# Norms and finished weights of layer 0 in PSUM on VectorE, and a new order of work on ScalarE and GpSimd

## What was changed

The norms no longer overwrite the weight in SBUF but stand in four PSUM banks, and VectorE makes all four of them, from the delta in PSUM and the weight. The finished weight is made in those banks as well. ScalarE's list begins with the order of the slots, and then goes through masks, evictions and roundings in another order; it also rounds the fourth chunk of x, which GpSimd did. The load of the last two blocks' weight and scales goes to GpSimd's queue. TensorE no longer splits its first groups into high and low halves, and starts the first products of a block on the high weights alone. Four adapters of layer 1, and no longer six, are prepared ahead of the first tile.

```diff
-L0_ORDER = (("all", 0, 0), ("high", 0, 1), ("low", 0, 1), ("high", 0, 2), ("high", 1, 0), ("low", 0, 2),
-            ("low", 1, 0), ("all", 1, 1), ("all", 1, 2), ("all", 2, 0), ("all", 2, 1), ("all", 2, 2), ("all", 0, 3),
-            ("all", 1, 3), ("all", 2, 3), ("all", 3, 0), ("all", 3, 1), ("all", 3, 2), ("all", 3, 3))
+L0_ORDER = (("all", 0, 0), ("all", 0, 1), ("all", 1, 0), ("all", 1, 1), ("all", 0, 2), ("all", 1, 2),
+            ("all", 2, 0), ("all", 2, 1), ("all", 2, 2), ("all", 0, 3), ("all", 1, 3), ("all", 2, 3),
+            ("all", 3, 0), ("all", 3, 1), ("all", 3, 2), ("all", 3, 3))
-EYE_AFTER = {0: 6, 3: 7, **{a: a + 4 for a in range(4, NA - 4)}}
-LOW_AFTER = {3: 6, 6: 7, **{a: a + 1 for a in range(7, NA - 1)}}
+EYE_AFTER = {a: a + 4 for a in range(NA - 4)}
+LOW_AFTER = {a: a + 1 for a in range(3, NA - 1)}
-        norms = w0_sb
+        norms = (ps0[:, 1, :], ps_w[:, :], ps_n[:, 0, :], ps_n[:, 1, :])
...
@@ sync @@
-            gather(sp, 0, 0, 4, order_of(sp, 0, 0, 4))
-            load_scale(2, 2, K)
-            load_w0(2, 2, K)
-            gather(sp, 0, 4, CB, order_of(sp, 0, 4, CB))
+            gather(sp, 0, 0, CB, order_of(sp, 0, 0, CB))
...
@@ gpsimd @@
-            def normalise(m):
-                pool.wait_ge(w0_in[m], 16)
-                pool.wait_ge(delta_ready, m + 1)
-                g.tensor_tensor(norms[:, m, :], w0_sb[:, m, :], delta[:, m, :], ALU.add).then_inc(sum_ready, 1)
-                pool.wait_ge(inv_ready, m + 1)
-                pool.wait_ge(sum_ready, m + 1)
-                g.tensor_tensor(norms[:, m, :], norms[:, m, :], inv_scale[:, m, :], ALU.mult).then_inc(norm01_ready, 1)
...
+            first_q(0)
+            load_scale(pool, 2, 2, K)
+            load_w0(pool, 2, 2, K)
...
+            first_q(1)
+            first_q(2)
+            g.memset(x1[:, :, B * S:], 0.0)
+            delta_one(0)
+            first_q(3)
+            x_low(0)
+            x_low(1)
             delta_one(1)
...
@@ scalar @@
-            inverse(0, 0, 1)
             act.wait_ge(order_ps_ready, 1)
             activation(order_i[:, :], order_ps, ACT.Copy, bias=float(B)).then_inc(order_ready, 1)
...
+            scales_out(0, 0, 1)
...
             x_high(0)
+            w0_high(0)
             masks_of(1, 0, 2)
-            w0_high(0)
-            inverse(2, 2, K)
+            x_high(1)
             delta_out(2)
+            masks_of(1, 2, 4)
             delta_out(3)
-            x_high(1)
-            masks_of(1, 2, KEEP)
+            masks_of(1, 4, 6)
+            scales_out(2, 2, K)
+            masks_of(1, 6, KEEP)
             x1_out(0, 0)
...
+            w0_high(1)
+            masks_of(2, 0, 1)
+            x_high(2)
+            masks_of(2, 1, 4)
+            x1_out(1, 0)
             load_w(2)
-            masks_of(2, 4, KEEP)
-            x1_out(1, 0)
+            masks_of(2, 4, 6)
             x1_out(1, 1)
             load_w(3)
-            masks_of(3, 0, 1)
+            masks_of(2, 6, KEEP)
+            x1_out(0, 2)
             w0_high(2)
-            masks_of(3, 1, 4)
+            masks_of(3, 0, 3)
             x1_out(1, 2)
-            masks_of(3, 4, KEEP)
+            x_high(3)
+            masks_of(3, 3, 5)
             x1_out(2, 0)
+            masks_of(3, 5, KEEP)
...
@@ vector @@
             def normalise(m):
-                if m == 2:
-                    dve.wait_ge(w0_in[2], 16)
-                    dve.wait_ge(inv_ready, 3)
-                dve.wait_ge(delta_ready, m + 1)
-                link(v.tensor_tensor(norms[:, m, :], w0_sb[:, m, :], delta[:, m, :], ALU.add))
-                v.tensor_tensor(norms[:, m, :], norms[:, m, :], inv_scale[:, m, :],
-                                ALU.mult).then_inc(norm23_ready, 1)
+                dve.wait_ge(delta_ps, m + 1)
+                dve.wait_ge(w0_in[min(m, 2)], 16)
+                if m >= 1:
+                    dve.wait_ge(delta_ready, m + 1)
+                v.scalar_tensor_tensor(norms[m], deltas[m], 0.5, w0_sb[:, m, :], ALU.mult,
+                                       ALU.add).then_inc(sum_ready, 1)
+                dve.wait_ge(inv_ready, min(m + 1, 3))
+                dve.wait_ge(sum_ready, m + 1)
+                v.tensor_tensor(norms[m], norms[m], inv_scale[:, m, :], ALU.mult).then_inc(norm_ready, 1)

             def finish_block(m):
-                to, n = q[:, m, :], norms[:, m, :]
+                to, n = q[:, m, :], norms[m]
                 link(v.tensor_tensor(to, to, n, ALU.subtract))
-                link(v.tensor_tensor(to, to, n, ALU.add))
+                link(v.tensor_tensor(n, to, n, ALU.add))
                 dve.wait_ge(scale_ready, min(m + 1, 3))
-                link(v.tensor_tensor(to, to, scale[:, m, :], ALU.mult))
+                link(v.tensor_tensor(n, n, scale[:, m, :], ALU.mult))
                 dve.wait_ge(delta_eye, m + 1)
-                v.tensor_tensor(to, to, delta[:, m, :], ALU.add).then_inc(weff_ready, 1)
+                v.tensor_tensor(n, n, delta[:, m, :], ALU.add).then_inc(weff_ready, 1)
...
-            for m in range(1, K):
+            normalise(0)
+            for m in range(K):
                 start_block(m)
-                pick(m, 0, 1)
-                w0_low(m - 1)
-                if m == 1:
-                    lists()
-                pick(m, 1, 5)
-                if m < K - 1:
-                    normalise(m + 1)
-                pick(m, 5, KEEP)
+                pick(m, 0, KEEP)
                 further_steps(m)
                 finish_block(m)
+                if m < K - 1:
+                    normalise(m + 1)
+                if m == 0:
+                    lists()
+                w0_low(m)
...
-            for a in range(FIRST, MADE):
-                eye(a)
-            for a in range(FIRST, MADE):
-                w_low(a)
@@ tensor, layer0 @@
-                    pe.wait_ge(w0_ready, m + 1)
+                    pe.wait_ge(w0_hi_ready, m + 1)
...
+                    if n == 1:
+                        pe.wait_ge(w0_ready, m + 1)
```

More of the change, by code:

```diff
@@ L38 @@
 MASKS = 8
-MADE = 6
 WARM = 14
 PAD_SLOTS = 8
+POOL_CHUNKS = ()
+ACT_CHUNKS = (0, 1, 2, 3)
 PITCH = (B + PAD_SLOTS) * S
@@ L45 @@
 BIG = 1.0e38
-L0_ORDER = (("all", 0, 0), ("high", 0, 1), ("low", 0, 1), ("high", 0, 2), ("high", 1, 0), ("low", 0, 2),
-            ("low", 1, 0), ("all", 1, 1), ("all", 1, 2), ("all", 2, 0), ("all", 2, 1), ("all", 2, 2), ("all", 0, 3),
-            ("all", 1, 3), ("all", 2, 3), ("all", 3, 0), ("all", 3, 1), ("all", 3, 2), ("all", 3, 3))
+L0_ORDER = (("all", 0, 0), ("all", 0, 1), ("all", 1, 0), ("all", 1, 1), ("all", 0, 2), ("all", 1, 2),
+            ("all", 2, 0), ("all", 2, 1), ("all", 2, 2), ("all", 0, 3), ("all", 1, 3), ("all", 2, 3),
+            ("all", 3, 0), ("all", 3, 1), ("all", 3, 2), ("all", 3, 3))
 GROUPS = tuple(step[1:] for step in L0_ORDER if step[0] in ("all", "low"))
 assert sorted(GROUPS) == [(m, c) for m in range(K) for c in range(CHUNKS)]
-EYE_AFTER = {0: 6, 3: 7, **{a: a + 4 for a in range(4, NA - 4)}}
-LOW_AFTER = {3: 6, 6: 7, **{a: a + 1 for a in range(7, NA - 1)}}
-assert sorted(EYE_AFTER.values()) == sorted(LOW_AFTER.values()) == list(range(MADE, NA))
+EYE_AFTER = {a: a + 4 for a in range(NA - 4)}
+LOW_AFTER = {a: a + 1 for a in range(3, NA - 1)}
+assert sorted(EYE_AFTER.values()) == sorted(LOW_AFTER.values()) == list(range(FIRST, NA))
 def adapter_mlp(nc, x, codebook, ids, w0, scales, lora_a, lora_bt, w1, out):
@@ L216, in adapter_mlp @@
         delta_ready = sem("delta_ready")
+        delta_eye = sem("delta_eye")
         sum_ready = sem("sum_ready")
-        delta_eye = sem("delta_eye")
-        norm01_ready = sem("norm01_ready")
-        norm23_ready = sem("norm23_ready")
+        norm_ready = sem("norm_ready")
         last_val_ready = sem("last_val_ready")
@@ L230, in adapter_mlp @@
         x_hi_ready = sem("x_hi_ready")
-        x3_hi_ready = sem("x3_hi_ready")
+        x_hi_pool = sem("x_hi_pool")
         x_ready = sem("x_ready")
@@ L280, in order_of, with wait_x_high, load_scale, load_w0 @@
             return load_values(eng, order_i[0:1, c * CB + begin:c * CB + end], 0, B - 1)
+        def wait_x_high(eng, c):
+            if c in POOL_CHUNKS:
+                eng.wait_ge(x_hi_pool, POOL_CHUNKS.index(c) + 1)
+            else:
+                eng.wait_ge(x_hi_ready, ACT_CHUNKS.index(c) + 1)
         def count_tiles(eng):
             return eng.value_load(tiles_i[0:1, 0:1], min_val=B // TB, max_val=MAX_TILES)
-        def wait_norm(eng, m):
-            eng.wait_ge(norm01_ready if m < 2 else norm23_ready, m % 2 + 1)
+        def load_scale(eng, i, begin, end):
+            eng.dma_start(inv_scale[:, begin:end, :], scales[begin:end].rearrange("(a m) n -> a m n", a=1)
+                          .broadcast_to([P, end - begin, D])).then_inc(slog_in[i], 16)
+        def load_w0(eng, i, begin, end):
+            eng.dma_start(w0_sb[:, begin:end, :], w0[:, begin:end, :]).then_inc(w0_in[i], 16)
         block = ctx.enter_context(nc.Block())
```

(155 more changed lines are left out.)

## The computation

```python
# layer 0: x [64, 32, 512]; weight [512, 512]; codebook of 64 values; lora_A [64, 512], lora_B [512, 64]
lora_delta = lora_B @ lora_A * 0.5
cb = codebook / clip(max(abs(codebook)), 1e-8)
scale = exp(scale_log)                       # one per row and group of 128 columns
normalized = (weight + lora_delta) / scale
idx = searchsorted((cb[:-1] + cb[1:]) * 0.5, normalized, side='left')
quantized = cb[idx]
w = (quantized - normalized) + normalized
w_eff = w * scale + lora_delta
x = x + x @ w_eff.T
# layer 1: each of the 64 batches has one of 16 adapters
x = x + einsum('bsi,boi->bso', x, L1_weight[itok])
```

## Baseline

| what | us |
|---|---|
| median of 3 runs (lowest, highest) | 191.14 (190.42, 192.58) |
| profiled execution, its span | 190.76, 189.0 |
| TensorE matmuls busy | 134.7 (71%) |
| VectorE busy | 131.3 (69%) |
| ScalarE busy | 91.4 (48%) |
| GpSimd busy | 75.1 (40%) |
| mean granted TensorE clock | 0.882 of full |

### Profiler output for the unedited kernel

How to read it: one execution, slowest core, us unless ns; L and a number is a source line. 1 busy time by engine, 2 the same in 40 slices (tenths; PEclk the granted TensorE clock), 3 DMA queues, 4 the chain that set the end, 5 groups by cost and what they waited for, 6 DMA issues and landing times.

```text
span 189.0 us, 2840 instructions
## 1 busy us (share of the span) xinstructions
PE 134.7 (71%) x539; PEld 106.0 (56%) x541; DVE 131.3 (69%) x182; ACT 91.4 (48%) x143; POOL 75.1 (40%) x73
## 2 busy tenths in 40 slices
PE   0497641970059930399999915999989999999950
PEld 0497211740047720277777704788868888888730
DVE  1829979299940799998635197397589899999700
ACT  2478424990230900675574460351795546594220
POOL 7479490379200299200000000007445574457821
PEclk9999995597557996579999995799999999999996
DMA  1859634383150750000003966098599772120211
GB/s 31 257 136 330 170 99 129 95 279 100 14 212 0 241 205 0 0 0 0 3 0 85 359 212 232 10 376 316 172 359 420 253 301 98 37 113 14 97 69 42
DMA packets 14700, 27.71 MB, mean 147 GB/s; under 512 B 2528, under 2 KB 10720, under 8 KB 12640
## 3 DMA queue, kind: packets, MB, share of 16 engines
q10 hardware_dynamic: 3696, 17.57, 26.4%
q1 hardware_dynamic: 9152, 5.82, 11.0%
q0 software_dynamic: 1840, 4.20, 5.8%
HBM read 23.38 MB, written 6.03 MB: 156 GB/s over the span
## 4 chain that ended last, share of the span: by engine, by line
PE 46%; DVE 23%; ACT 9%; DMA 8%; issue 5%; ACTq 2%; DVEq 2%; POOL 2%; POOLq 0%
PE ps L946 28%; PE ps L896 14%; DVE q L751 6%; DVE q L776 4%; DVE q L777 4%; DMA result<-w_sb,row_now 3%; DMA lora<-lora_bt 3%; ACT x L504 3%; DMA raw<-w_t 3%; DVE pairs L267 2%; DVE q L781 2%; DVE q L779 2%; DVE w_sb L770 2%; PE ps_n L896 2%; PE ps_w L896 2%
## 5 line engine op out<-in xcount | busy, mean ns | idle before, releaser
L946 PE MATMUL ps<-pairs,tile_parts 128*128 x276 | 65.6, 400 | 7.2 <-DVE tile_parts L842 7.1
L896 PE MATMUL ps<-pairs,tile_parts 128*128 128x512 f32 x156 | 44.9, 454 | 30.3 <-DVE tile_parts L786 17.4
L946 PEld LDWEIGHTS ps<-pairs,tile_parts 128*128 128x128 f32 x276 | 53.2, 194 | 19.6 <-issue 8.5
L445 POOL DMA_INDIRECT result<-w_sb,row_now x23 | 32.3, 1403 | 76.0 <-ACT w_sb L539 66.6
L896 PEld LDWEIGHTS ps<-pairs,tile_parts 128*128 128x128 f32 x156 | 34.2, 222 | 40.8 <-DVE tile_parts L786 18.4
L267 DVE TENSOR_TENSOR pairs<-raw,pairs 128x2048 fp32r<-128x2048 f32 x16 | 36.5, 2286 | 6.2 <-ACT pairs L532 6.2
L751 DVE COPY_PREDICATED q<-x,ps_v 128x512 f32<-128x512 uint16 x32 | 23.5, 735 | 13.0 <-ACT x L504 12.1
L532 ACT ACTIVATE pairs<-raw 128x2048 fp32r<-128x2048 f32 x16 | 30.6, 1912 | 3.2 <-DVE raw L263 3.2
L267 POOL TENSOR_TENSOR pairs<-raw,pairs 128x2048 fp32r<-128x2048 f32 x4 | 18.4, 4604 | 11.0 <-ACT pairs L509 10.9
L538 ACT ACTIVATE row_now<-row_i x23 | 4.6, 201 | 36.1 <-PE ps L946 32.3
L504 ACT ACTIVATE x<-w_sb,neg_steps 128x512 bf16<-128x512 f32 x32 | 20.5, 710 | 0.1
(11 more groups left out here) (122 smaller groups left out, 102.7 us busy)
## 6 DMA issues: line engine op xcount, KB each, us to landing
raw<-w_t ACTq DMA_DIRECT2D x16, 1024.0 KB, 5.1
raw<-x_t SPq DMA_DIRECT2D x56, 64.0 KB, 2.0
raw<-scales SPq DMA_DIRECT2D x2, 256.0 KB, 4.7
w_sb<-w SPq DMA_DIRECT2D x2, 256.0 KB, 5.1
raw<-scales SPq DMA_DIRECT2D x1, 512.0 KB, 4.9
w_sb<-w SPq DMA_DIRECT2D x1, 512.0 KB, 5.8
raw<-x_t ACTq DMA_DIRECT2D x8, 64.0 KB, 3.8
result<-w_sb,row_now POOLq DMA_INDIRECT x23, 4.2
```

The source lines that it names most:

```text
L445: g.indirect_dma_start(rows, bass.IndirectOffsetOnAxis(row_now[:, h:h + 1], 0), y[:, h, :], None, bounds_check=B * S - 1, oob_is_err=False ...
L896: last = mm(bank(m, c), w[:, m, k * P:(k + 1) * P], cols[:, :, k, :], start=(n == 0 and k == 0), stop=(n == 2 and k == K - 1))
L946: last = mm(ps_y[:, h, :], xs[:, h, k * P:(k + 1) * P], pairs[:, bass.ds(at + (low + k * D), D)], start=(n == 0 and k == 0), stop=(n == 2 ...
```

## Timing with the edit

The kernel now needs 15.7% less time.

| what | before | after |
|---|---|---|
| median, us (lowest, highest) | 190.78 (190.14, 192.58) | 161.25 (160.13, 161.51) |
| ratio, with its 95% interval | | 0.843 (0.836 to 0.850) |
| span of the profiled execution, us | 189.0 | 159.5 |
| end of layer 0's last product, us | 109.2 | 86.1 |
| from there to the end, us | 79.8 | 73.4 |

Each median is that of four runs, the three of the kernel before shown earlier among them. Layer 0 gives 23.1 us and layer 1 6.4 us. The following lines are from the timeline of VectorE after: block 0's four finishing passes, then the picks of block 2 (where VectorE takes codebook values by a mask), its first two finishing passes, and the picks of block 3.

A forecast was written before the change was run, and what follows sets the result against it. The prediction took layer 0 as bounded by the VectorE and ScalarE loop that finishes its four blocks, with TensorE mostly waiting. Layer 0 saves about 16 us, layer 1 3: 191 - 16 - 3 = 172 us, range 162 to 182.

The forecast's parts named there:

- Passes that wait for GpSimd: Layer 0's block finishes: with norms in PSUM, first two passes save about 10.5 us over four blocks, remaining passes perhaps 3.
- VectorE makes two more norms, 2.8 us: Layer 0: a cost of 2.8 us, as VectorE makes two more norms of two passes of 0.7 us each.
- an early start: Start of layer 0: the earlier slot order and the first norm without GpSimd give about 2 us.
- The early order of slots: Start of layer 0: the earlier slot order, together with the first norm without GpSimd, gives about 2 us.
- Each norm behind the finish before it leaves VectorE waiting for a mask three times, 2.5 us: Layer 0, between blocks: norms standing after the previous block's finish cost three mask waits, some 2.5 us in all.
- 6 us saved on the wait behind the eviction: Layer 0, block 2: fewer evictions ahead of masks and an earlier TensorE take 6 us off VectorE's wait of 7.86.
- Worth about 4, count 3 net: Layer 1: first tile no longer waits for adapters 4 and 5, worth about 4 us, counted as 3 net.
- The discount of 1 us for the moved work: Layer 1: about 4 us counted as 3, since the adapters' 6 us of VectorE work fall between tiles.
- The way to the other side: Whole kernel: PSUM doesn't spare VectorE, evictions inside masks wait for slow-clocked TensorE, layer 1 starves; about 196 us.

## Looking back

### Where the forecast was right, and the step that failed

The forecast was 172 us with a range of 162 to 182; measured were 161.25 us. It had the main cause and its size, 13.5 us forecast and 13.8 measured. It failed in what it charged for VectorE's extra norms, left two gains in layer 0 out of its sum, and took the gain in layer 1 at half.

**The main cause, as measured.** In the kernel before, VectorE's passes over two SBUF operands stood still while GpSimd made the low parts of x or added identities: one took 4.87 us where it takes 0.69 alone, and the sixteen passes that finish the weights took 23.9 us instead of 11.5. Putting the norms and the finished weights in PSUM and letting VectorE make all norms, with all else as before, gave 175.4 us, 15.0 of the 29.5. With GpSimd's low parts of x left out and nothing else changed but what TensorE reads in their place, the kernel before took 179.3 us instead of 191.2, with the operands of those sixteen passes still in SBUF. The other two parts: the new order of work in the engines' lists with the moved loads 8.2 us (175.4 to 167.2), and four adapters prepared instead of six 6.0 us (167.2 to 161.25).

The Trainium skill, "SBUF — State Buffer", section "Who interferes with whom", says that a VectorE instruction with two SBUF inputs contends with a GpSimd instruction that reads SBUF, and that one with at most one SBUF input, outside the 2-port modes, does not. The runs agree on both: 4.93 us beside a GpSimd pass of 4.50 with both operands in SBUF, 0.69 us beside one of 4.53 with one operand in PSUM.

**Passes that wait for GpSimd: right, and well sized.** The forecast took 13.5 us for passes that no longer wait. Between the traces of before and of the kernel with only the norms moved (to PSUM, and all of them to VectorE), the finishes and the norm made between them shrank by 2.0, 4.8 and 7.0 us in blocks 0, 1 and 2, 13.8 in all. What it didn't see is that the 7.0 us of block 2 had two cures. In the kernel before, GpSimd waited 16.18 us for VectorE to make a norm, and its passes then fell beside VectorE's finish. With that wait gone and VectorE's norms still in SBUF the kernel took 182.9 us, 8.3 less than before, and PSUM gave some 7 more.

**"VectorE makes two more norms, 2.8 us": this step failed.** The passes last what the forecast said, 0.7 us each, but they didn't lengthen the path. Together with 2 us for an early start, the forecast had 0.8 us lost here; measured, block 0's finish began 2.9 us earlier, at 23.00 instead of 25.88 us. The first norm had been on the path already, made by GpSimd in passes of 1.28 and 1.27 us where VectorE needs two of 0.70, and the first pick came 0.5 us earlier. GpSimd's passes, above all those of the second norm, gone now, had held up VectorE's small searches in block 0 (one took 1.27 us instead of 0.28); they take 1.3 us less in all. VectorE reads a count of steps into a register ahead of that finish; the change moves this read to an earlier place, and the pause there went from 1.18 to 0.27 us, 0.9 us that the forecast didn't name (0.5 + 1.3 + 0.9 make 2.7 of the 2.9). Between the finishes of blocks 0 and 1, and of 1 and 2, VectorE makes one norm each, as before; the fourth norm now falls behind the finish of block 2, beside TensorE's last stretch of layer 0, where TensorE doesn't wait for it. The early order of slots shows nothing here: the first rounding of x began at 21.73 us, before at 21.52.

**"Each norm behind the finish before it leaves VectorE waiting for a mask three times, 2.5 us", against 6 us saved on the wait behind the eviction: about right together.** That made 3.5 us; 4.1 were measured, nearly all between the finishes of blocks 1 and 2. The waits right behind the norms are only 0.18, 0.26 and 0.26 us, because VectorE makes the low part of the weight in that time, but others follow in the same blocks, up to 1.9 us. Part of the eviction's wait had a root the forecast didn't name: the copy of the row list stood late in ScalarE's list. TensorE stood idle for 12 us and came back at 0.50 of its full clock (1.2 GHz). Moving that copy alone brought the kernel before from 190.4 to 187.7 us (0.8 to 4.0 us less, with 95%); TensorE then still waited 7.7 us for the low half of block 1's weight.

**Two gains in layer 0 that the sum lacked.** TensorE starts its last stretch on the high weights 0.7 us behind block 2's finish instead of 1.5, and spends 29.1 us in it instead of 30.5. Behind 10.83 us of idle time it had run its first 4 us at 0.50 of full clock, and behind 0.38 us it runs at the full clock. So layer 0's gain comes to 13.8 + 2.9 + 4.1 + 0.8 + 1.4 = 23.0 us, with 16 forecast and 23.1 measured.

**"Worth about 4, count 3 net" for layer 1: mis-sized, 6.0 measured.** With six adapters prepared and all else as after, TensorE stood idle 6.53 us ahead of the first tile, and then ran 5.4 us at 0.50 of full clock; its products in layer 1 took 1.7 us longer in all. The discount of 1 us for the moved work was rather too small: TensorE idles 2.4 us in layer 1 after, and idled 0.1 us between the tiles with six prepared. What the forecast missed is the gross gain, 8.2 us and not 4.

**The way to the other side came only in small part.** PSUM operands did spare VectorE. Evictions inside the masks of block 2 did wait for a TensorE whose granted clock was 0.50 between 41 and 46 us, but for 0.55 and 1.20 us only. Layer 1 didn't starve: its first tile follows without idle time. Which part of the 8.2 us of the new lists and loads belongs to which edit was not tested by runs. The traces say only where they come: from the kernel with only the norms moved to the kernel after, layer 0 gets shorter by 2.2 us ahead of block 0's finish, 4.3 between there and block 2's, 0.8 at TensorE's restart and 1.1 in its last stretch.

### What to carry to other kernels

When passes of one shape on VectorE take 0.7 us here and 2 to 5 us there, look up in GpSimd's timeline what ran at the same time. If they end together, move one of VectorE's two operands to PSUM, or move GpSimd's pass to where VectorE waits anyway: a wait in GpSimd's list can be what puts it in the worst place. Before charging for work that is moved to another engine, ask whether that engine's time is on the path at that place, and what the work cost where it stood. A buffer prepared ahead of a stage costs in full if the stage waits for it, and more if TensorE comes back from the wait at a lower clock: 8.2 us here, against 2.3 us of idle time for the same work between tiles.

### What was not expected of the hardware

GpSimd pays too when it comes second: its pass of 128 columns, 0.45 us alone, took 0.91 in the kernel before with all norms made by VectorE in SBUF, where it started at 11.39 us, behind VectorE's norm pass that ran from 11.30 to 11.99. VectorE's predicated copies, which read a mask from SBUF and a value from PSUM, were not held up at all: 0.74 us at 24.0 us beside a GpSimd pass that ran from 23.5 to 28.0, in the kernel before. And a PSUM operand cost VectorE nearly nothing at 512 columns of float32, 0.69 to 0.70 us a pass against 0.69 from SBUF.
